# Sixteen pieces a slot, loads two units ahead and of 128 rows, in a sign-convolution kernel

## The edit

The slots have 128 partitions. A piece is 7 columns (16 pieces a unit) in place of 28. Loads take 128 rows of DRAM, of which the last 16 are the next image's and are not used; the last image of each half is loaded with 112 rows. Two units are loaded at the start, not three. In turn u, the store of each piece of unit u is followed by the load of the same piece of unit u+2, into slot (u+2) % 3, which unit u-1 used. The turns are unrolled, not looped. The signs and averages of unit u+1 no longer come ahead of the last adds and products of unit u.

```diff
-CHUNKS = 4
+CHUNKS = 16
 CW = W // CHUNKS
-FIRST_CHUNKS = 1
-STORE_LEAD = 1
+FIRST_CHUNKS = 4
+LOAD_LEAD = 2
-MEAN_LEAD = 2
...
-        slots = sb("slots", [H, SLOTS, W, HC], F32)
+        slots = sb("slots", [FULL, SLOTS, W, HC], F32)
...
+        x_rows = x.rearrange("b h w c -> (b h) w c")
+        out_rows = out.rearrange("b h w c -> (b h) w c")
+
+        def dram_chunk(t, u, j, rows):
             half, image = u // IMAGES, u % IMAGES
-            if isinstance(u, int):
-                return t[image, :, j * CW:(j + 1) * CW, half * HC:(half + 1) * HC]
-            return t[bass.ds(image, 1), :, j * CW:(j + 1) * CW,
-                     bass.ds(half * HC, HC)].rearrange("a h w c -> (a h) w c")
+            return t[image * H:image * H + rows, j * CW:(j + 1) * CW, half * HC:(half + 1) * HC]
...
             def load(u, slot, j):
-                sp.dma_start(slots[:, slot, j * CW:(j + 1) * CW, :],
-                             dram_chunk(x, u, j)).then_inc(loaded[slot], 16)
+                rows = FULL if u % IMAGES < IMAGES - 1 else H
+                sp.dma_start(slots[0:rows, slot, j * CW:(j + 1) * CW, :],
+                             dram_chunk(x_rows, u, j, rows)).then_inc(loaded[slot], 16)
...
-            def turn(u, slot, round_, refill):
-
+            def turn(u):
+
+                ahead = u + LOAD_LEAD
                 sp.wait_ge(added, GROUPS * (u + 1))
-                for j in range(CHUNKS + STORE_LEAD):
-                    if j < CHUNKS:
-                        store(u, slot, j)
-                    k = j - STORE_LEAD
-                    if refill and k >= 0:
-                        sp.wait_ge(stored[slot][k], 16 * (round_ + 1))
-                        load(u + SLOTS, slot, k)
+                for j in range(CHUNKS):
+                    store(u, u % SLOTS, j)
+                    if ahead < UNITS:
+                        if ahead >= SLOTS:
+                            sp.wait_ge(stored[ahead % SLOTS][j], 16 * (ahead // SLOTS))
+                        load(ahead, ahead % SLOTS, j)
...
-            for u in range(SLOTS):
+            for u in range(LOAD_LEAD):
                 for j in range(FIRST_CHUNKS if u == 0 else 0, CHUNKS):
                     load(u, u, j)
...
-            with sp.Fori(0, rounds) as r:
-                for s in range(SLOTS):
-                    turn(r * SLOTS + s, s, r, True)
-            for u in range(rounds * SLOTS, UNITS):
-                turn(u, u % SLOTS, u // SLOTS, u < refills)
+            for u in range(UNITS):
+                turn(u)
...
-            def unit(u, slot, after_first=True, last=False):
+            def unit(u, slot, after_first=True):
                 half = u // IMAGES
+                pair_averages(u, slot, 0)
                 for g in range(GROUPS):
                     n = u * GROUPS + g
-                    if g % PAIR == PAIR - MEAN_LEAD:
-                        if g < GROUPS - MEAN_LEAD:
-                            pair_averages(u, slot, g // PAIR + 1)
-                        elif not last:
-                            pair_averages(u + 1, (slot + 1) % SLOTS, 0)
+                    if g % PAIR == 0 and g + PAIR < GROUPS:
+                        pair_averages(u, slot, g // PAIR + 1)
...
-            def unit(u, slot, build_next=False, last=False):
+            def unit(u, slot, build_next=False):
+                for g in range(LEAD):
+                    sign(u, slot, g)
                 for g in range(GROUPS):
-                    ahead = g + LEAD
-                    if ahead < GROUPS:
-                        sign(u, slot, ahead)
-                    elif not last:
-                        sign(u + 1, (slot + 1) % SLOTS, ahead - GROUPS)
+                    if g + LEAD < GROUPS:
+                        sign(u, slot, g + LEAD)
                     add(u, slot, g)
                     if build_next:
                         build(1, g)
```

More of the change, by code:

```diff
@@ L89, in conv_preact @@
         block = ctx.enter_context(nc.Block())
-        def dram_chunk(t, u, j):
+        x_rows = x.rearrange("b h w c -> (b h) w c")
+        out_rows = out.rearrange("b h w c -> (b h) w c")
+        def dram_chunk(t, u, j, rows):
             half, image = u // IMAGES, u % IMAGES
-            if isinstance(u, int):
-                return t[image, :, j * CW:(j + 1) * CW, half * HC:(half + 1) * HC]
-            return t[bass.ds(image, 1), :, j * CW:(j + 1) * CW,
-                     bass.ds(half * HC, HC)].rearrange("a h w c -> (a h) w c")
+            return t[image * H:image * H + rows, j * CW:(j + 1) * CW, half * HC:(half + 1) * HC]
         @block.sync
@@ L101, in load @@
             def load(u, slot, j):
-                sp.dma_start(slots[:, slot, j * CW:(j + 1) * CW, :],
-                             dram_chunk(x, u, j)).then_inc(loaded[slot], 16)
+                rows = FULL if u % IMAGES < IMAGES - 1 else H
+                sp.dma_start(slots[0:rows, slot, j * CW:(j + 1) * CW, :],
+                             dram_chunk(x_rows, u, j, rows)).then_inc(loaded[slot], 16)
             def store(u, slot, j):
-                sp.dma_start(dram_chunk(out, u, j),
-                             slots[:, slot, j * CW:(j + 1) * CW, :]).then_inc(stored[slot][j], 16)
-            def turn(u, slot, round_, refill):
-                sp.wait_ge(added, GROUPS * (u + 1))
-                for j in range(CHUNKS + STORE_LEAD):
-                    if j < CHUNKS:
-                        store(u, slot, j)
-                    k = j - STORE_LEAD
-                    if refill and k >= 0:
-                        sp.wait_ge(stored[slot][k], 16 * (round_ + 1))
-                        load(u + SLOTS, slot, k)
+                sp.dma_start(dram_chunk(out_rows, u, j, H),
+                             slots[0:H, slot, j * CW:(j + 1) * CW, :]
+                             ).then_inc(stored[slot][j], 16)
+            def turn(u):
+                ahead = u + LOAD_LEAD
+                sp.wait_ge(added, GROUPS * (u + 1))
+                for j in range(CHUNKS):
[4 more added lines that the diff above has]
+                        load(ahead, ahead % SLOTS, j)
             for j in range(FIRST_CHUNKS):
@@ L134, in _ @@
                                  ).then_inc(taps_loaded, 16)
-            for u in range(SLOTS):
+            for u in range(LOAD_LEAD):
                 for j in range(FIRST_CHUNKS if u == 0 else 0, CHUNKS):
                     load(u, u, j)
-            refills = UNITS - SLOTS
-            rounds = refills // SLOTS
-            with sp.Fori(0, rounds) as r:
-                for s in range(SLOTS):
-                    turn(r * SLOTS + s, s, r, True)
-            for u in range(rounds * SLOTS, UNITS):
-                turn(u, u % SLOTS, u // SLOTS, u < refills)
+            for u in range(UNITS):
+                turn(u)
             for s in range(SLOTS):
@@ L183, in unit_sums @@
                     nc.scalar.activation(unread[:, g % 2, :, :],
-                                         slots[:, slot, :, g * GC:(g + 1) * GC], ACT.Copy,
+                                         slots[0:H, slot, :, g * GC:(g + 1) * GC], ACT.Copy,
                                          accum_out=stats[:, slot, g:g + 1]).then_inc(sums_ready, 1)
@@ L236, in unit @@
                     product.then_inc(conv_ready, 1)
-            pair_averages(0, 0, 0)
             unit(0, 0, after_first=False)
@@ L244, in _ @@
             for u in range(lead + 1, UNITS):
-                unit(u, u % SLOTS, last=u == UNITS - 1)
+                unit(u, u % SLOTS)
         @block.vector
@@ L280, in sign @@
                 nc.vector.tensor_scalar(signs[:, g % SIGN_BUFS, :, 1:W + 1, :],
-                                        slots[:, slot, :, g * GC:(g + 1) * GC].rearrange(
+                                        slots[0:H, slot, :, g * GC:(g + 1) * GC].rearrange(
                                             "p w (q c) -> p q w c", c=QC),
@@ L288, in add @@
                 dve.wait_ge(conv_ready, u * GROUPS + g + 1)
-                here = slots[:, slot, :, g * GC:(g + 1) * GC]
+                here = slots[0:H, slot, :, g * GC:(g + 1) * GC]
                 buffer = conv[(slot * GROUPS + g) % CONV_BUFS]
@@ L306, in _ @@
                 build(0, g)
-            for g in range(LEAD):
-                sign(0, 0, g)
             unit(0, 0)
```

## The program it belongs to

```python
def _gn(v, G=32, eps=1e-5):
    B_, H_, W_, C_ = v.shape
    g = v.reshape(B_, H_, W_, G, C_ // G)
    m = jnp.mean(g, axis=(1, 2, 4), keepdims=True)
    s = jnp.var(g, axis=(1, 2, 4), keepdims=True)
    return ((g - m) / jnp.sqrt(s + eps)).reshape(v.shape)

# x: (16, 112, 112, 256) float32, kernel: (3, 3, 256, 1)
xq = ste_sign(_gn(x))            # +1 where >= 0, else -1
kq = ste_sign(kernel)
conv = conv_general_dilated(xq, kq, strides (1, 1), 'SAME', feature_group_count=256)
return x + conv
```

## Baseline

| | |
|---|---|
| time, median of 3 | 1511.39 us (1506.46 to 1511.89) |
| profiled execution, time and span | 1511.64 us, 1509.9 us |
| DVE busy | 867.1 us (57%) |
| PE busy | 828.4 us (55%) |
| ACT busy | 530.1 us (35%) |
| moved by DMA | 414.20 MB, mean 274 GB/s |
| packets under 2 KB | 807052 of 807521 |
| the chain that ended last | DMA 55%, SyncE's queue 32%, PE 5%, DVE 2% |
| one load or store of 1568 KB, issue to landing | 14.3 us |

### One profiled run, no edit

One profiled execution on the slowest core, in us unless ns is written; L12 is line 12 of the kernel. 1 busy time (PEld: TensorE's weight loads), 2 busy tenths in 40 slices (PEclk: granted clock), 3 DMA queues, 4 the chain that ended last, 5 costly groups with the idle time before them and its releaser, 6 DMA issues.

```text
span 1509.9 us, 32179 instructions
## 1 busy us (share of the span) xinstructions
PE 828.4 (55%) x12800; PEld 797.3 (53%) x12800; DVE 867.1 (57%) x1062; ACT 530.1 (35%) x1281; POOL 4.2 (0%) x18
## 2 busy tenths in 40 slices
PE   0794466536565644764455656447653656464570
PEld 0784366536465544664455646447653556463570
DVE  6894466436664645664656636556643666264670
ACT  0562334413343323343233424224441334243340
POOL 1000000000000000000000000000000000000000
PEclk9996778757876777786678858777866787577885
DMA  9999999999999999999999999999999999999999
GB/s 224 237 264 277 279 264 282 280 282 283 270 291 278 274 275 282 277 290 272 276 279 270 291 273 290 284 268 282 285 282 274 281 264 279 268 271 276 282 268 250
DMA packets 807521, 414.20 MB, mean 274 GB/s; under 512 B 4236, under 2 KB 807052, under 8 KB 807388
## 3 DMA queue, kind: packets, MB, share of 16 engines
q1 hardware_dynamic: 807388, 412.09, 110.4%
HBM read 206.55 MB, written 205.52 MB: 273 GB/s over the span
## 4 chain that ended last, share of the span: by engine, by line
DMA 55%; SPq 32%; PE 5%; issue 3%; DVE 2%; ACT 0%; DVEq 0%; ACTq 0%
DMA out_dram<-slots 52%; SPq L102 20%; SPq L106 12%; PE conv L231 4%; DMA slots<-x_dram 4%; DVE slots L291 1%; DVE signs L280 1%; SPq L132 1%; ACT unread L183 0%; PE averages L209 0%; DVE bands L249 0%; SPq L140 0%; DVEq L43 0%; SPq L111 0%; ACT stats L175 0%
## 5 line engine op out<-in xcount | busy, mean ns | idle before, releaser
L231 PE MATMUL conv<-signs,bands 112*128 112x112 fp8e4 x12288 | 792.8, 228 | 63.7 <-issue 36.9
L231 PEld LDWEIGHTS conv<-signs,bands 112*128 112x128 fp8e4 x12288 | 749.2, 106 | 87.5 <-issue 76.3
L183 ACT ACTIVATE unread<-slots 112x896 uint8<-112x896 f32 x512 | 481.7, 942 | 576.0 <-DMA slots<-x_dram 576.0
L280 DVE TENSOR_SCALAR signs<-slots,stats 112x896 fp8e4<-112x896 f32 x512 | 348.6, 681 | 493.1 <-ACT stats L175 492.8
L291 DVE TENSOR_TENSOR slots<-slots,conv 112x896 f32<-112x896 f32 x512 | 554.0, 1082 | 97.5 <-PE conv L231 96.8
L209 PE MATMUL averages<-stats,averager 112*112 112x2 f32 x512 | 92.5, 250 | 576.4 <-ACT unread L183 542.1
L209 PEld LDWEIGHTS averages<-stats,averager 112*112 112x112 f32 x512 | 81.7, 204 | 583.5 <-ACT unread L183 510.1
L175 ACT COPY stats<-averages 112x2 f32<-112x2 f32 x256 | 41.0, 160 | 356.1 <-PE averages L209 356.1
L183 ACT ACTIVATION_READ_ACCUMULATOR unread<-slots 112x1 f32 x512 | 95.8, 187 | 0.0
L273 DVE TENSOR_TENSOR bands<-mask,pattern 112x672 uint32<-112x672 uint32 x32 | 25.9, 850 | 0.0
L252 DVE TENSOR_SCALAR bands<-bands 112x6144 f32<-112x6144 f32 x1 | 3.4, 3360 | 10.7 <-DMA bands<-kern_dram 10.7
(11 more groups left out here) (5 smaller groups left out, 0.5 us busy)
## 6 DMA issues: line engine op xcount, KB each, us to landing
slots<-x_dram SPq DMA_DIRECT2D x128, 1568.0 KB, 14.3
out_dram<-slots SPq DMA_DIRECT2D x128, 1568.0 KB, 14.3
bands<-kern_dram SPq DMA_DIRECT2D x6, 126.0 KB
bands<-kern_dram SPq DMA_DIRECT2D x2, 84.0 KB
bands<-kern_dram SPq DMA_DIRECT2D x2, 42.0 KB
```

The source lines that it names most:

```text
L183: nc.scalar.activation(unread[:, g % 2, :, :], slots[:, slot, :, g * GC:(g + 1) * GC], ACT.Copy, accum_out=stats[:, slot, g:g + 1]).then_i ...
L231: product = nc.tensor.matmul(sums_to[:, c, 0:W], bands[:, at:at + FULL], signs[:, g % SIGN_BUFS, c // QC, dw:dw + W, c % QC], start=dw == ...
L280: nc.vector.tensor_scalar(signs[:, g % SIGN_BUFS, :, 1:W + 1, :], slots[:, slot, :, g * GC:(g + 1) * GC].rearrange("p w (q c) -> p q w c", ...
```

## A guess before measuring

The prediction took transfers to bound the kernel: a first turn beginning at about 68 us, 30 turns of 41 us, then 52 us for two units of stores, giving 1350 us, range 1280 to 1500.

## On the chip

The kernel now needs 2.2% more time.

The changed kernel takes 1545.44 us (median of 4 runs, 1543.36 to 1549.25) against 1511.64 us for the kernel before in the same comparison: ratio 1.0222, 95% interval 1.0173 to 1.0271. It is 34 us slower where 161 us faster were forecast.

The account below looks back on a forecast made before the run.

Parts of the forecast that it names:

- The step that failed: In each turn, full 128-row loads mixed finely with stores come near 346 GB/s: about 40 us, 41 with some loss.
- The load: In each turn, 7.34 MB of 128-row loads near 346 GB/s were to take 21.2 us.
- The store: In each turn, the stores were to take 18.6 us, from 346 GB/s seen at 601 to 606 us before the change.
- The named way to the other side: Loads stay at 246 GB/s whatever their rows: turn 48.4 us, kernel 1572 us; slower by over 0.5% had chance 0.16.
- the order: In each turn, unit u+2 loads into a slot whose stores were issued one turn earlier, removing loads' waits for stores.
- the forecast's own terms: Start about 68 us, 26.1 us of loads and 18.6 us of stores (44.7) per unit before the change, tail 52 us.
- compute: Hardly the limit: the last unit's compute runs 32 us from first sum to last add, alone.
- a fixed time per issue: Issue in the queue isn't the limit either: 32 pieces were estimated to take 18 to 36 us.
- The first turn: Begins at about 68 us: unit 0 landed by 35, computed in 33.
- the forecast's 52 us: At the end, two units of stores at the tail's 245 GB/s were to take 52 us.

## Afterwards

### Why the prediction was wrong

The forecast was 1350 us (1280 to 1500), and the changed kernel took 1545.44 us, 2.2% slower than before (ratio 1.0222, 1.0173 to 1.0271).

**The main cause is the 16 unused rows in the loads.** With 112-row loads alone put back, all else as changed, the kernel took 1442.77 us: 103 us less than the changed kernel and 4.6% less than the kernel before (ratio 0.954, 0.9459 to 0.9622). The unused rows raise what a turn moves from 12.85 to 13.76 MB, 7.1%, and the rate did not rise for it: 292 GB/s with 128 rows and 295 GB/s with 112, over the same 1000 us. That is 47.1 us a turn against 43.6; 30 turns would make 105 us, and 103 were measured.

**The step that failed** is the rate of the turn: "full 128-row loads, mixed finely with stores, come near the 346 GB/s", so 40 to 41 us a turn. It was 47.2 us, and the 6.2 us too few in each of 30 turns are 186 of the 195 us by which the forecast missed. The forecast added up 21.2 us for the load at 346 GB/s and 18.6 us for the store, 39.8 us, and one more for loss. At the 290 GB/s that loads alone reach, the load takes 25.3 us: 4.1 of the 7.4 us between 39.8 and 47.2. The other 3.3 us come on top when 128-row loads alternate with stores; why is open.

- The load: with 128 rows, loads alone rise from 244 to 290 GB/s (at nearly the same DMA share, 1.21 and 1.20), but with 7.34 MB in place of 6.42 a load goes from 26.3 to 25.3 us: even this speedup hardly pays the added bytes. I took them to reach 346 GB/s, a rate no row showed for a load.
- The store: its 346 GB/s was read from 5 us of the kernel before. It does come back where the pieces are coarse and the loads have 112 rows: with four pieces and 112 rows, 2 us in a store ran at 348 GB/s and 2 us in a load at 231, and the mean of 286 is what 346 and 244 one after the other give. But with 128-row loads the total is 292 to 296 GB/s, in four pieces as in sixteen, where 290 and 346 one after the other would give 313, and the stores alone at the end of the changed kernel run at 285 GB/s. So the two rates, each read where it stood, could not be added up for the new mixture.

**The named way to the other side** was that loads stay at 246 GB/s: 48.4 us a turn and 1572 us. It was 27 us off, and the measured turn of 47.2 us is within 3% of it, but not by its mechanism: loads alone did become faster, and the time was lost among the stores. That the kernel would be slower at all had a chance of 0.16.

**Right in direction: the order.** Loading two units ahead into a slot whose stores were issued a turn earlier removes the waits of loads for a store just issued: 162.9 us in 58 waits before, none after. The new order alone, in four pieces and with 112 rows, took 1491.91 us (ratio 0.9895, 0.9855 to 0.9935): 17 us off, far less than the waits add up to, and less than the forecast's own terms give for it (68 + 30 x 44.7 + 52 = 1461 us). A turn took 45.3 us and not 44.7, and the end took 61 us and not 52. With two units loaded at the start in place of three there are also 30 turns with loads and not 29. The signs that no longer come ahead are part of this run; what they are worth apart isn't known. With sixteen pieces too it is 1442.77 us, 49 us more off, the rate rising from 286 to 295 GB/s; the forecast had no term for that. With 128 rows the finer pieces bring nothing: 1531.11 us in four, 1545.44 in sixteen. So in four pieces the unused rows raised the rate (286 to 296 GB/s) and cost 39 us; in sixteen they did not raise it and cost 103.

**Right: compute and a fixed time per issue do not bound the turn.** Issue looked as if it did: the queue is full in the changed kernel, 32 pieces of about 1.46 us. But with the same number of pieces and 112 rows a turn is 3.3 us shorter, and with a quarter of the pieces and 128 rows it is hardly shorter at all. With nothing ahead of it an issue is short: the very first load of the kernel before, of 1568 KB, four times the size of a piece, takes 0.37 us in the queue. So the queue is busy because what comes behind it holds it back; whether that is the making of the 512-byte packets or their transfer isn't told apart. Grouping four stores and four loads changed nothing either (1540.68 us). Compute would allow a much shorter turn: with runs of 3584 bytes, every instruction of the engines kept, the kernel took 1188.78 us.

**The ends.** The first turn begins at 67.9 us (68 forecast). From the last load's landing to the end it is 59 us; the forecast's 52 us counted the stores alone and left out that the last unit is computed before them. These 7 us and the 186 of the turns make up the miss.

**What the rate hangs on.** Loading the unused rows by separate transfers took 1611.05 us, so the added data cost in either shape, and more when apart. With runs of 3584 bytes in place of 512, the bytes and the engines' instructions the same and 112 rows in the loads, the kernel took 1188.78 us at 363 GB/s (its result is another, since the channels stand in other places). The limit of about 295 GB/s in the alternation thus belongs to the 512-byte runs and the layout that goes with them. The run with 3584 bytes changes the packets' size and the order of the addresses together, so which of the two it is stays open; and so does why 128 rows help loads alone by 19% and loads among stores by 3.5% in four pieces (286 to 296 GB/s) and not at all in sixteen (295 to 292).

The Trainium skill, page "SBUF — State Buffer", section "The DMA setup-cost knee", says to use 128 partitions and the largest transfer one can for work bound by transfers. For loads alone the first half agrees with these traces (290 against 244 GB/s). For this kernel, where the last 16 of the 128 rows are not used, the measurements decide against both halves: in sixteen pieces 112 rows beat 128 by 103 us, and with 112 rows pieces of 392 KB beat pieces of 1568 KB by 49 us. The page "DMA: Bandwidth & Descriptors" of the Trainium skill, section "Specifications", gives 512 bytes as the smallest transfer for the full rate; here loads and stores in turn stop at 295 GB/s with runs of 512 bytes and reach 363 with runs of 3584.

### What to carry to other kernels

Before padding a transfer with unused rows, ask for a rate that rises by more than the bytes do, in the stage where the kernel spends its time: here loads alone rose by 19% for 14% more bytes, and the alternation of loads and stores did not rise at all in sixteen pieces, and by 3.5% for 7% more bytes in four. A rate read from 5 us holds for the transfers that move there: before it is carried to other rows, other pieces or a finer mixture, look for a mean over a whole period of that mixture, or call the rate open and widen the range. A queue that is full of short issues may only be held back by what it feeds: change the number of issues and the bytes one at a time to see which it is.

### What the runs showed of the hardware that was not expected

- Loads alone from 112 rows run at 244 GB/s and from 128 rows at 290, at nearly the same DMA share (1.21 and 1.20); beside stores, in sixteen pieces, both end at 292 to 295 GB/s with a share of 1.03 to 1.04.
- With 112 rows the size of a piece matters for the alternation: 286 GB/s in pieces of 1568 KB, 295 in pieces of 392 KB. With 128 rows it hardly does, and the other way (296 and 292).
- Loads and stores in flight by turns keep rates of their own in four pieces of 112 rows, 231 and 348 GB/s in neighbouring stretches of 2 us; 162.9 us of waits that broke up this alternation, once removed, gave back only 17 us.
- Four small loads a turn of 16 rows each, 7% more bytes, beside loads of 112 rows: the rate of everything fell from 295 to 278 GB/s, and the kernel took 168 us more.
- 3584-byte runs gave 363 GB/s with compute already in the way, against 295 with 512-byte runs.
